# Masked queries of a decoder layer moved from GpSimd to ScalarE, with a new written order on every engine

## The chip, the cores and the metric

One core of one Trainium2 chip runs the whole kernel. The metric is the device time of one execution in microseconds (us), and the number to forecast is the median over the runs of the changed kernel. The engines are called by the profile's names: PE is TensorE (its matmuls), PEld its weight loads, DVE VectorE, ACT ScalarE, POOL GpSimd, SP the engine that issues most DMAs.

## The reference

A decoder layer over x of shape (32, 128, 128) and a context of the same shape, in float32: self-attention, an mLSTM-like cross-attention with 8 heads of 16 columns, and a mixture of 8 experts with the 2 best taken, each followed by x = layernorm(x + branch).

```python
x = layernorm(x + attn(x, Wq, Wk, Wv))
# cross: q = x, k = v = ctx; per head, over s, t of the 128 rows
log_D = tril(cs[s] - cs[t]) + ig[t];  D = exp(log_D - max(log_D))
C = (qh @ kh.T / sqrt(16)) * D
h = C / (max(abs(C.sum(-1)), exp(-max_log_D)) + 1e-6) @ vh;  hn = norm(h) * out_w
x = layernorm(x + hn)
scores = norm of (x @ W_A[e].T) per expert; top 2; softmax of the two scores
y = silu((x @ W_A.T) @ W_B.T) * (x @ W_up.T) @ W_down.T of the chosen experts
x = layernorm(x + weighted sum of y)
```

## The kernel before, in words

The 32 batches go in 8 groups of four (G = 4, a tile is 128 rows by 4 batches by 128 columns). For each group: self-attention ("a" steps), the gates and their running sums ("j"), for each half of the heads of each batch a decay matrix ("m") and a score product ("q"), the product with the values and its transposition ("u"), the head norm and layernorm ("n"), the router's scores ("h"). The groups are joined in four units of 2, 3, 2 and 1 groups. A unit is routed ("r", "w"), its rows are scattered to DRAM by expert ("s"), loaded and transposed ("x"), sent through the experts in blocks of 128 rows ("b" loads the expert's weights, "g" and "d" are the two products, "y" stores), gathered and combined ("f"). The last unit takes no scatter: it runs all experts over its one group ("e", "o").

Each engine's order is written out by hand as a string of letters (ORDER), one letter for each step of a lane; `walk` runs through it and takes the next step of that lane in which the engine has a part. An engine executes strictly in that order: a wait in it holds everything behind it. Semaphores carry the dependences between engines.

The steps around the change. The score product of one batch (L942, on PE) multiplies the context's transpose with a masked query: `qmask` holds for each of four heads the query's transpose with the rows of the other heads set to zero, 128 partitions by 4 heads by 128 columns; the upper and the lower 64 rows serve one half of the heads each. qmask has two buffers; batch i may be written once the score products of batch i-2 have read theirs (the wait `qk_ps(2 * (i - 2) + 1)`). Before, lane "k" of POOL makes it (L709) by one product of x1T with headmask, both broadcast. The other products of 512 columns that POOL makes in this part, each once in a group, are vaug (L688), decay_w (L699) and one half of decay_x (L527). POOL also makes every power -1/2 (rstd L680, L735, hrstd L718), hscale (L725, 256 columns), and the scatters and gathers (L751, L768).

DVE makes, between the rest: f_neg (L1313), the gate chain (L1317 to L1342), the score times decay (cmat, L1361), nrm (L1370 and L1375), hn (L1389) and res2 (L1393) of the head norm. ACT empties most PSUM banks and makes the exponentials: decay (L1145) and hidsq (L1182) both empty the one bank psM, in which PE writes mb (L923, L924) and hidden (L981); probs L1109 is the softmax; y_out (L1217) the last layernorm. ACT, which reads x1T's PSUM bank and writes x1T (L1127), waits from the third group on for the last qmask of the group two before.

```python
"k": [(("qmask", i), "G") for i in range(G)],
```

Of the kernel before, what the change touches and what calls it, by code (L numbers as in the profile page):

```python
# [5 lines left out]
ALU = mybir.AluOpType  # L6
ACT = mybir.ActivationFunctionType
# [21 lines left out]
UNITS = (2, 3, 2, 1)  # L29
LANES = "pilcajvkmqunhrwbsxgdyfeo"  # L30
ORDER = {
    "T": "apaaaapppppapappjpppppppppajqajmaaamamujaumqamumumqumauajqaauauaqqmjmamjmuahumqhumuhaqmjhuamuaahuaum"
         "ajqmqamjumuauqhumqhmahjumuahmqajahuauaqjrmmmmuahuamuqhumqhmuhaamjhaauuaauqjmamamuxmugqjghmauhujmqdhg"
         "umuadghqxmjhuamuamqdmamuguadqguahudmqghamdghxjmdghdgmauhdgdgxujqrdgdgdgdguaxujqdmgmdgmdamgdagaaxuhgd"
         "guadmqdaghdumudhqjmuhaumxqjgguhdgjuqdgxmdgdgdmgmdgxumdgudhqgmduhgdmguhqxmdggdhdgmdghxudgdgurdgdgxqdg"
         "dgduudgxgddggdgdgxdhdgegdgdedexhggedgdgxedgdhdgehdggxedgdedghedgxgedodggedgdgxededgegdgodgxedgdgdedg"
         "eedoeeeoeeeoeeeoeeeeeoo",
    "A": "aaaaapappppppppppppajajmaamaaumuammumunmumauajauaunamamjammuhumhumunhamjhuamuaauhunmaamjamumuuhunmhm"
         "ahumjhuamjaahuunammmamuahuwmuhunmhmuhaamhjaauuaunjamammuxumgghmauhunmjhdumuagdhgxmjhuamunmadmmuguaau"
         "gdhuamdnghmdghxmdghdgmauhdgdgxudgdgdjgdguxunajwdmgmdgmdamgdagaxuagdhgudamdghdumundhmuhuamxgjgdguhunj"  # L40
         "dgxmdgdgdmgmdgxumdgudhgmdufhgdmgunhxmfdggdhdgmdghxudgdgudgdgxdgdgduwudngxgddggdgdgxdhdgegdgddexhgged"
         "gdgxedgdhdghdggxedgdedghedgxgdfdggedfgdgxededwgfgdgdgxedgdgdedgedeeeeeeeeeeefff",
    "V": "pvappppaiaiavjjjqaqvaqqanqqanjqqjnavqnqajnqaqqaqhnhjqjqnhanhqvaqnjqqnanqahqnjhqjhjqhrnrqnaqvnqaqwahn"
         "qqhaqwhnjqhjanvjaqqnanqaqgghjnqqjnqhhqgghjvnqqanqqnggaqnghaqhganhgghrggrggjqqwjgngjqgqwgngngaaggqqag"
         "hnqqahnhqqjfgjggnhgfqfgngqnggffgqqgffffhgfqgqhjngghgnghrggrggqqgwgwngggnggnggeggeehggggefghfgefhggff"
         "gefffghrggeffefggeffgfgfwewgoggoegegggeoeeeoefefofeefefoeefeffoffof",
    "G": "vcccavkkkjkankkvjknknaknkjvnkknankkkjvwnksnssssanskksvsjknnkaknjkvnknknakwkssssjsnsnsksssksvsanfkkff"
         "fjknfnffffkfnwsssssnssnsefffffffffffffewfefefefffefffefefff",
    "S": "lcllllbbbblxxxlbbxbbybbxbbybbxbbybbbbybbbbybbbyxxxbbxbbybbxbbybfbxbfbybbxbbybbxbbybbbbybbbbyxxbbbyxb"
         "bxbbybbxbbybbxbbfybfbbbyfbbbyyfff",  # L50
}


# [34 lines left out]
def decoder_kernel(nc, x, ctx_in, wq, wk, wv, igate_w, igate_b, fgate_w, fgate_b, out_w,  # L88
                   w_a, w_b, w_up, w_down, out):
    B, S, D = x.shape  # L90
# [5 lines left out]
    G = 4  # L96
    N = G * S
    GROUPS = B // G
    HG = 4
# [34 lines left out]
    with ExitStack() as ctx:  # L134
        def sb(name, shape, dt=F32):
            return ctx.enter_context(nc.sbuf_tensor(name, shape, dt))
# [4 lines left out]
        def sem(name):  # L141
            return ctx.enter_context(nc.semaphore(name))

        def stage(name, per=1):
            return Stage(sem(name), per)
# [38 lines left out]
        headmask = sb("headmask", [128, HG])  # L184
# [62 lines left out]
        x1T = [sb(f"x1T{i}", [D, G, S]) for i in range(2)]  # L247
        cT = [sb(f"cT{i}", [D, G, S]) for i in range(2)]
        qmask = sb("qmask", [D, 2, HG, S])
# [113 lines left out]
        const_ready = sem("const_ready")  # L363
# [22 lines left out]
        x1T_ps, x1T_sb = stage("x1T_ps"), stage("x1T_sb")  # L386
# [6 lines left out]
        qmask_out = stage("qmask_out")  # L393
        mb_ps, qk_ps, decay_out, cmat_out = stage("mb_ps"), stage("qk_ps"), stage("decay_out"), stage("cmat_out")
# [56 lines left out]
        def lane(letter):  # L451
# [26 lines left out]
            "k": [(("qmask", i), "G") for i in range(G)],  # L478
            "m": [(("mb", k), "TA") for k in range(HALVES)],
            "q": [(("qk", k), "V" if k % 2 else "TV") for k in range(HALVES)],  # L480
            "u": [((part, b), "TA") for b in range(G) for part in ("u", "uT")],
# [126 lines left out]
        def _(pool):  # L608
# [73 lines left out]
            def ab(g, step):  # L682
                p = g % 2
                if step == "vaug":
                    pool.wait_ge(*vmean_out(g))
                    if g >= 2:
                        pool.wait_ge(*u_ps((g - 1) * HALVES - 1))
                    pool.tensor_tensor(vaug[p][:, :, 0:DH], cin[p][:].rearrange("t b (h d) -> t (b h) d", d=DH),  # L688
                                       vmean[:].unsqueeze(2).to_broadcast([S, GH, DH]),
                                       ALU.subtract).then_inc(vc_out.sem, 1)  # L690
                elif step == "rstd1":
                    rstd(g, mv1, var1, rstd1, mv1_out, var1_out, rstd1_out, x1_out)
                elif step == "spread":
                    pool.wait_ge(*gated(g, "arow2"))
                    if g == 0:
                        pool.wait_ge(rows_ready, 1)
                    if g >= 2:
                        pool.wait_ge(*mb_ps((g - 1) * HALVES - 1))
                    pool.tensor_tensor(decay_w[p][:], arow2[:].bitcast(F32).unsqueeze(1).to_broadcast([4 * GH, G, S]),  # L699
                                       batch_rows[:].unsqueeze(2).to_broadcast([4 * GH, G, S]),  # L700
                                       ALU.mult).then_inc(arows_out.sem, 1)
                    pool.wait_ge(*gated(g, "amax2"))
                    spread_heads(pool, g, 1).then_inc(maxrows1_out.sem, 1)
                elif step[0] == "qmask":
                    i = g * G + step[1]
                    pool.wait_ge(*x1T_sb(g))
                    if i >= 2:
                        pool.wait_ge(*qk_ps(2 * (i - 2) + 1))
                    pool.tensor_tensor(qmask[:, i % 2, :, :], x1T[g % 2][:, step[1], :].unsqueeze(1).to_broadcast([D, HG, S]),  # L709
                                       headmask[:].unsqueeze(2).to_broadcast([D, HG, S]),  # L710
                                       ALU.mult).then_inc(qmask_out.sem, 1)
                elif step[0] == "norm":
                    i = 2 * g + step[1]
                    heads = slice(step[1] * 2 * H, (step[1] + 1) * 2 * H)
                    pool.wait_ge(*hvar_out(i))
                    if i >= 2:
                        pool.wait_ge(*hn_out(i - 2))
                    pool.tensor_tensor(hrstd[:, heads], hvar[:, heads], minushalf[:, 0:2 * H], ALU.pow)\  # L718
                        .then_inc(hrstd_out.sem, 1)
                    pool.wait_ge(*hrstd_out(i))  # L720
                    if i == 0:
                        pool.wait_ge(outw_ready, 1)
                    else:
                        pool.wait_ge(*hn_out(i - 1))
                    pool.tensor_tensor(hscale[:].rearrange("p (b h) d -> p b h d", b=2),  # L725
                                       hrstd[:, heads].rearrange("p (b h) -> p b h", b=2).unsqueeze(3).to_broadcast([S, 2, H, DH]),
                                       outw_s[:].rearrange("p (h d) -> p h d", d=DH).unsqueeze(1).to_broadcast([S, 2, H, DH]),
                                       ALU.mult).then_inc(hscale_out.sem, 1)
                elif step == "rstd2":
                    pool.wait_ge(*mv2_out(2 * g + 1))  # L730
                    if g:
                        pool.wait_ge(*x2_out(g - 1))
                    pool.tensor_tensor(var2[:], mv2[:, :, 1], epsilon[:, 0:G], ALU.add).then_inc(var2_out.sem, 1)
                    pool.wait_ge(*var2_out(g))
                    pool.tensor_tensor(rstd2[:], var2[:], minushalf[:, 0:G], ALU.pow).then_inc(rstd2_out.sem, 1)  # L735
# [335 lines left out]
        def _(act):  # L1071
# [15 lines left out]
            def ab(g, step):  # L1087
# [15 lines left out]
                elif step == "exp":  # L1103
# [4 lines left out]
                    for i in range(G):  # L1108
                        ins = act.activation(probs[:, i, :], psA[1][:, i * S:(i + 1) * S], ACT.Exp,  # L1109
                                             bias=negmax[:, i:i + 1], scale=1.0, accum_out=rowsum[:, i:i + 1])  # L1110
# [17 lines left out]
                elif step == "gates":  # L1128
# [3 lines left out]
                    if g:  # L1132
                        act.wait_ge(*gated(g - 1, "logf"))
                    act.activation(f_ln[:], f_exp[:], ACT.Ln, bias=1.0).then_inc(fln_out.sem, 1)
                elif step == "am":
                    act.wait_ge(*am_ps(g))
                    if g:
# [2 lines left out]
                elif step[0] == "mb":  # L1140
                    i = g * HALVES + step[1]
# [5 lines left out]
                elif step[0] == "u":  # L1147
                    b = step[1]
                    i = g * HALVES + 2 * b
# [4 lines left out]
                elif step[0] == "uT":  # L1154
                    b = step[1]
                    i = g * HALVES + 2 * b
# [5 lines left out]
                elif step[0] == "norm":  # L1162
                    i = 2 * g + step[1]
# [13 lines left out]
                elif step[0] == "hidden":  # L1177
                    i = g * G + step[1]
# [492 lines left out]
```

## Time and profile before

| what | us |
|---|---|
| runs | 496.95, 501.56, 493.89 |
| median of the runs | 496.95 |
| the profiled execution, its own time | 495.58 |
| its span, from the first to the last instruction | 493.8 |
| busy in the span: PE, DVE, POOL, ACT | 400.6, 357.4, 292.0, 244.1 |

The span is what the trace shows; the profiled execution took 1.8 us more than its span. Busy times are sums of instruction durations on one engine. A matmul's end is modelled, and spans on POOL are rough.

### The profile page before, as it was taken

The numbers are of one execution on the slowest core, as the hardware profiler recorded it, in microseconds if no ns is written. First come the engines' busy times: TensorE is split into PE (matmuls) and PEld (weight loads), VectorE is DVE, ScalarE is ACT, GpSimd is POOL, SyncE is SP. The second block draws the span as 40 slices with busy tenths as digits, with TensorE's granted clock in tenths as the row PEclk, the third lists the DMA queues.
The fourth block names the chain that finished last, engine by engine and source line by source line (L and its number), as shares of the span: only waits on it lengthen the run. The fifth ranks groups of instructions, "written<-read, shape, count | busy, mean of one in ns | idle before, by whom it ended". The sixth has DMA issues, their size and how long they took to land. (4 is left out here: it accounts for less than half of the span.)

```text
span 493.8 us, 9063 instructions
## 1 busy us (share of the span) xinstructions
PE 400.6 (81%) x2682; PEld 281.7 (57%) x2706; DVE 357.4 (72%) x1076; ACT 244.1 (49%) x600; POOL 292.0 (59%) x319
## 2 busy tenths in 40 slices
PE   6858869887868879999869987998969889799840
PEld 4735435453434545567748655867857667586530
DVE  1744797798787887988897769988844478875860
ACT  2565464754644655665455635665523533653222
POOL 7241554566398863553588897744582477515771
PEclk9997997999878979999999997999987989899985
DMA  8980101001033012223544542756856757461111
GB/s 196 293 247 1 44 0 44 2 1 44 1 118 106 29 55 65 82 80 124 196 162 145 207 126 96 236 188 228 293 182 228 230 173 261 164 215 33 49 42 43
DMA packets 61361, 62.10 MB, mean 126 GB/s; under 512 B 6640, under 2 KB 49152, under 8 KB 61312
## 3 DMA queue, kind: packets, MB, share of 16 engines
q1 hardware_dynamic: 57728, 54.17, 33.0%
q0 software_dynamic: 3584, 7.35, 5.1%
q8 instruction: 22, 0.36, 0.3%
q14 instruction: 27, 0.22, 0.1%
HBM read 16.34 MB, written 14.88 MB: 63 GB/s over the span
## 5 line engine op out<-in xcount | busy, mean ns | idle before, releaser
L1021 PE MATMUL psG<-xsT,expert_w 128*128 128x128 f32 x616 | 85.9, 287 | 1.0 <-DMA expert_w<-wts 1.0
L1021 PEld LDWEIGHTS psG<-xsT,expert_w 128*128 128x128 f32 x616 | 79.7, 202 | 7.1 <-issue 4.0
L1036 PE MATMUL psT<-expert_w,hidden_rows 128*128 128x128 f32 x308 | 52.8, 296 | 16.4 <-DVE hidden_rows L1618 14.6
L1036 PEld LDWEIGHTS psT<-expert_w,hidden_rows 128*128 128x128 f32 x308 | 43.7, 200 | 38.5 <-DVE hidden_rows L1618 27.6
L709 POOL TENSOR_TENSOR qmask<-x1T,headmask 128x512 f32<-128x512 f32 x32 | 33.7, 1061 | 41.7 <-PE psB L942 29.4
L1145 ACT ACTIVATE decay<-psM 128x512 f32<-128x512 f32 x64 | 38.4, 600 | 36.0 <-PE psM L924 31.8
L718 POOL TENSOR_TENSOR hrstd<-hvar,minushalf 128x16 f32<-128x16 f32 x16 | 46.5, 2907 | 14.8 <-DVE hvar L1381 14.8
L924 PE MATMUL psM<-decay_x,decay_w 128*128 128x512 f32 x64 | 40.8, 638 | 15.0 <-issue 5.8
L1203 ACT ACTIVATE hidden_rows<-psG 128x256 f32<-128x256 f32 x77 | 29.5, 384 | 43.8 <-PE psG L1021 43.2
L1613 DVE SCALAR_TENSOR_TENSOR hidden_rows<-hidden_rows,psG 128x256 f32<-128x256 f32 x77 | 31.9, 414 | 17.6 <-ACT hidden_rows L1203 16.9
L1361 DVE SCALAR_TENSOR_TENSOR cmat<-psB,decay 128x512 f32<-128x512 f32 x52 | 34.5, 685 | 13.5 <-PE psB L942 7.4
L1210 ACT COPY chunk_rows<-psT 128x128 f32<-128x128 f32 x77 | 20.4, 265 | 31.8 <-PE psT L1036 30.9
L981 PE MATMUL psM<-aw,x2T 128*128 128x512 f32 x64 | 34.6, 622 | 1.2 <-ACT decay L1145 1.1
L751 POOL DMA_INDIRECT xs_d<-x,pos_lo x28 | 28.7, 1026 | 10.9 <-issue 6.3
L1618 DVE TENSOR_TENSOR hidden_rows<-hidden_rows,psG 128x256 f32<-128x256 f32 x77 | 32.4, 420 | 2.6
L768 POOL DMA_INDIRECT y_rows<-ys_d,pos_lo x28 | 27.5, 982 | 11.2 <-issue 7.1
L942 PE MATMUL psB<-qmask,cT 64*128 64x512 f32 x104 | 31.2, 678 | 1.3 <-ACT u_sb L1160 1.2
L751 POOL DMA_INDIRECT xs_d<-x,pos_hi x28 | 26.9, 959 | 8.5 <-issue 8.5
L768 POOL DMA_INDIRECT y_rows<-ys_d,pos_hi x28 | 26.8, 956 | 8.5 <-issue 8.5
L1182 ACT ACTIVATE hidsq<-psM 128x512 f32<-128x512 f32 x32 | 19.1, 596 | 19.4 <-PE psM L981 19.3
L1418 DVE TENSOR_REDUCE sc<-hidsq 128x8 f32<-128x512 f32 x32 | 21.7, 679 | 6.9 <-ACT hidsq L1182 6.6
L923 PEld LDWEIGHTS psM<-future,identb 128*128 128x128 bf16 x64 | 6.5, 101 | 31.5 <-issue 12.3
(272 smaller groups left out, 931.2 us busy)
## 6 DMA issues: line engine op xcount, KB each, us to landing
expert_w<-wts SPq DMA_DIRECT2D x77, 384.0 KB, 2.7
chunk_rows<-xs_d SPq DMA_DIRECT2D x17, 256.0 KB
ys_d<-chunk_rows SPq DMA_DIRECT2D x17, 256.0 KB
xs_d<-zeros SPq DMA_DIRECT2D x14, 256.0 KB, 3.9
xin<-in_x SPq DMA_DIRECT2D x8, 256.0 KB, 3.2
cin<-in_ctx SPq DMA_DIRECT2D x8, 256.0 KB, 3.5
out<-y_out SPq DMA_DIRECT2D x8, 256.0 KB, 2.5
chunk_rows<-in_L_ffn_W_down SPq DMA_DIRECT2D x1, 1024.0 KB, 6.9
```

The lines of the kernel that those rows point to most:

```text
L709: pool.tensor_tensor(qmask[:, i % 2, :, :], x1T[g % 2][:, step[1], :].unsqueeze(1).to_broadcast([D, HG, S]), headmask[:].unsqueeze(2).to_b ...
L718: pool.tensor_tensor(hrstd[:, heads], hvar[:, heads], minushalf[:, 0:2 * H], ALU.pow)\
L751: pool.indirect_dma_start(xs_d[u % 2], bass.IndirectOffsetOnAxis(ap=pos[u % 2][:, k:k + 1], axis=0), x2[u % 3][:, k, :], None).then_inc(sc ...
L768: pool.indirect_dma_start(t[:, k, :], None, ys_d[u % 2][0:BLOCKS[u] * 128, :], bass.IndirectOffsetOnAxis(ap=pos[u % 2][:, k:k + 1], axis=0))\
L924: pe.matmul(psM[:], decay_w[p][:, k // 2, :], decay_x[p][:, h0:h0 + HG, :].rearrange("r h s -> r (h s)"), start=False, stop=True).then_inc ...
L981: pe.matmul(psM[:], x2T[:, i, :], aw[:], start=True, stop=True).then_inc(hid_ps.sem, 1)
L1021: ins = pe.matmul(psG[n % 2][:, c0:c0 + S], expert_w[n % AHEAD][:, s * F + f * 128:s * F + (f + 1) * 128], xsT[j % 2][:, i, :], start=True ...
L1036: ins = pe.matmul(psT[:, 0:128], hid[n % 2][:, f * S:(f + 1) * S], expert_w[n % AHEAD][:, 2 * F + f * D:2 * F + (f + 1) * D], start=(f == ...
L1145: act.activation(decay[i % 2][:].rearrange("t h s -> t (h s)"), psM[:], ACT.Exp, scale=-1.0)\
L1361: dve.scalar_tensor_tensor(out=cmat[i % 2][:].rearrange("t h s -> t (h s)"), in0=score_bank(i)[:], scalar=float(DH) ** -0.5, in1=decay[i % ...
L1613: dve.scalar_tensor_tensor(out=silu2[n % 2], in0=tanh[n % 2], scalar=1.0, in1=psG[n % 2][:, 0:F], op0=ALU.add, op1=ALU.mult).then_inc(silu ...
L1618: dve.tensor_tensor(hid[n % 2], silu2[n % 2], psG[n % 2][:, F:2 * F], ALU.mult)\
```

## The change

Lane "k" is given to ACT. A qmask is made by four ACTIVATE instructions of 128 columns in place of one product of 512 on POOL: each is Identity with the head's column of headmask as scale, a number for each partition. The waits are the same; the first qmask waits in addition for const_ready, as headmask is made by POOL. The semaphore is raised once, by the fourth instruction. In all there are 32 instructions fewer on POOL and 128 more on ACT. The order strings of all five engines (T, A, V, G, S for PE, ACT, DVE, POOL, SP) are written anew; the steps of every lane stay the same and keep their order within the lane. By what the change says of itself, the new order was laid out with a lock of the SBUF ports that DVE and POOL share taken into account.

```diff
 ORDER = {
...
-    "A": "aaaaapappppppppppppajajmaamaaumuammumunmumauajauaunamamjammuhumhumunhamjhuamuaauhunmaamjamumuuhunmhm"
...
+    "A": "aaaaaappppppppppapkpkjpkajamammuaamuakmumunmaaukmujaakuunakjkmmamamuuuhunmhmakhkmujhuamaahumunkmamuk"
...
-    "G": "vcccavkkkjkankkvjknknaknkjvnkknankkkjvwnksnssssanskksvsjknnkaknjkvnknknakwkssssjsnsnsksssksvsanfkkff"
...
+    "G": "vcccavjanvjnnanjvnnanjvwnsnsassnsssjsnavnjnvnnanwssssssnjsansssssnfjffvfnfnfffffnwssssssssnnfffffffe"
...
-            "k": [(("qmask", i), "G") for i in range(G)],
+            "k": [(("qmask", i), "A") for i in range(G)],
...
-                elif step[0] == "qmask":
-                    i = g * G + step[1]
-                    pool.wait_ge(*x1T_sb(g))
-                    if i >= 2:
-                        pool.wait_ge(*qk_ps(2 * (i - 2) + 1))
-                    pool.tensor_tensor(qmask[:, i % 2, :, :], x1T[g % 2][:, step[1], :].unsqueeze(1).to_broadcast([D, HG, S]),
-                                       headmask[:].unsqueeze(2).to_broadcast([D, HG, S]),
-                                       ALU.mult).then_inc(qmask_out.sem, 1)
...
+                elif step[0] == "qmask":
+                    i = g * G + step[1]
+                    act.wait_ge(*x1T_sb(g))
+                    if i >= 2:
+                        act.wait_ge(*qk_ps(2 * (i - 2) + 1))
+                    if i == 0:
+                        act.wait_ge(const_ready, 1)
+                    for h in range(HG):
+                        ins = act.activation(qmask[:, i % 2, h, :], x1T[g % 2][:, step[1], :], ACT.Identity,
+                                             scale=headmask[:, h:h + 1])
+                    ins.then_inc(qmask_out.sem, 1)
```

## Rows read from the trace of the kernel before

**Rows 1.** The page: busy time by engine, and the granted clock in 40 slices.

```profile
PE 400.6 (81%) x2682; PEld 281.7 (57%) x2706; DVE 357.4 (72%) x1076; ACT 244.1 (49%) x600; POOL 292.0 (59%) x319
...
PEclk9997997999878979999999997999987989899985
```

**Rows 2.** Windows: stretch, length; PE, PEld, DVE, ACT, POOL busy; clock, DMA share, GB/s.

```profile
30.00:350.00 320.00, 267.79 (x1889) 178.20 (x1910) 256.88 (x756) 176.25 (x435) 197.98 (x180) 0.94 0.30 100
350.00:494.00 144.00, 110.14 (x670) 86.10 (x668) 87.27 (x265) 54.03 (x137) 79.42 (x93) 0.89 0.47 155
```

**Rows 3.** Waits of PE and PEld, 30 to 350 us: total us, times, longest us.

```profile
PE psM L924 <- ACT hidsq L1182: 4.4, 4, 2.2
...
PE psM L923 <- ACT decay L1145: 3.1, 6, 0.7
...
PEld psM L923 <- ACT hidsq L1182: 9.9, 8, 3.0
...
PEld psM L923 <- ACT decay L1145: 6.9, 9, 1.4
...
PEld psA L868 <- ACT probs L1109: 5.3, 5, 2.0
...
PEld psM L981 <- ACT decay L1145: 3.0, 6, 0.8
```

**Rows 4.** Instructions of tile qmask on POOL: ns min/median/max; who waited for the tile's instructions.

```profile
L709 POOL TENSOR_TENSOR qmask<-x1T,headmask x32: 1032/1040/1222, 29.6 to 324.9; 128x512 f32<-128x512 f32 x32
...
  POOL qmask L709: 29.4, 7
```

**Rows 5.** Four forms on DVE by tile: ns min/median/max.

```profile
L1389 DVE TENSOR_TENSOR hn<-u_sb,hscale x16: 415/426/1252, 59.1 to 365.3; 128x256 f32<-128x256 f32 x16
...
L1370 DVE SCALAR_TENSOR_TENSOR nrm<-sum_abs,expm_e x16: 156/174/3001, 54.4 to 356.5; 128x16 f32<-128x16 f32 x16
L1375 DVE TENSOR_TENSOR nrm<-nrm x16: 151/165/2433, 54.9 to 357.0; 128x16 f32<-128x16 f32 x16
...
L1313 DVE SCALAR_TENSOR_TENSOR f_neg<-f_in x8: 278/489/2299, 31.1 to 295.5; 32x128 f32<-32x128 f32 x8
```

**Rows 6.** The same four forms by line: busy us, mean ns, idle before.

```profile
L1389 DVE TENSOR_TENSOR hn<-u_sb,hscale 128x256 f32<-128x256 f32 x16 | 11.9, 746 | 9.8 <-POOL hscale L725 9.7
...
L1370 DVE SCALAR_TENSOR_TENSOR nrm<-sum_abs,expm_e 128x16 f32<-128x16 f32 x16 | 7.9, 492 | 2.3 <-ACT sum_abs L1168 2.2
...
L1375 DVE TENSOR_TENSOR nrm<-nrm 128x16 f32<-128x16 f32 x16 | 6.0, 374 | 0.0
L1313 DVE SCALAR_TENSOR_TENSOR f_neg<-f_in 32x128 f32<-32x128 f32 x8 | 5.9, 734 | 0.3
```

**Rows 7.** Timeline of DVE, then POOL, 120 to 124 us: start, duration.

```profile
120.70 1.25 DVE L1389 TENSOR_TENSOR hn<-u_sb,hscale 128x256 f32<-128x256 f32 x1
...
120.62 2.22 POOL L709 TENSOR_TENSOR qmask<-x1T,headmask 128x512 f32<-128x512 f32 x2
```

**Rows 8.** Timeline of DVE, then POOL, 90 to 94 us.

```profile
91.74 0.28 DVE L1313 SCALAR_TENSOR_TENSOR f_neg<-f_in 32x128 f32<-32x128 f32 x1
...
90.45 2.90 POOL L718 TENSOR_TENSOR hrstd<-hvar,minushalf 128x16 f32<-128x16 f32 x1
```

**Rows 9.** ACT instructions of 128 columns: by line, then a timeline of four in a row.

```profile
L1210 ACT COPY chunk_rows<-psT 128x128 f32<-128x128 f32 x77 | 20.4, 265 | 31.8 <-PE psT L1036 30.9
...
L1217 ACT ACTIVATE y_out<-x,nmr,rstd 128x128 f32<-128x128 f32 x32 | 13.2, 483 | 14.8 <-POOL nmr L780 14.8
...
477.34 1.65 ACT L1217 ACTIVATE y_out<-x,nmr,rstd 128x128 f32<-128x128 f32 x4 [4.89 <-POOL nmr L780]
```

**Rows 10.** Waits of DVE for POOL, 30 to 350 us.

```profile
DVE hn L1389 <- POOL hscale L725: 6.9, 6, 1.8
...
DVE x L1301 <- POOL rstd L680: 3.8, 2, 1.9
...
DVE x L1412 <- POOL rstd L735: 2.4, 3, 1.6
```

More of the change, by code:

```diff
@@ L31 @@
 ORDER = {
[L32 to L37, printed above, removed]
@@ L38 @@
-    "A": "aaaaapappppppppppppajajmaamaaumuammumunmumauajauaunamamjammuhumhumunhamjhuamuaauhunmaamjamumuuhunmhm"
[L39 to L46, printed above, removed]
-    "G": "vcccavkkkjkankkvjknknaknkjvnkknankkkjvwnksnssssanskksvsjknnkaknjkvnknknakwkssssjsnsnsksssksvsanfkkff"
-         "fjknfnffffkfnwsssssnssnsefffffffffffffewfefefefffefffefefff",
@@ L49 @@
-    "S": "lcllllbbbblxxxlbbxbbybbxbbybbxbbybbbbybbbbybbbyxxxbbxbbybbxbbybfbxbfbybbxbbybbxbbybbbbybbbbyxxbbbyxb"
-         "bxbbybbxbbybbxbbfybfbbbyfbbbyyfff",
+    "T": "apaapaapppapappppjpppppappjpqajamamamuamujamqaumumqaaujmuaaquauaqqjmjmmamuauuqhumqhmahjmuahumaahumuq"
+         "maamuqmujaqjahumuhqmahjmuahmuaahquauaqjjramammumuqhumuahqjmahamuauhqamajhuaumammjmuxugqaghjmudhuggmq"
+         "dajhxumuahqdmahuaumqdmagmuamudqgaughudmxqhdgmghdamdghgmdgxhdgdgjujuqrdgdgxdggduaujqaaaadggadxaddggmj"
+         "mdgmduamujhdqmuhujmqhumuhqmxhggudgdgxumdgdqmgdmudgxmgdugqhdgmduhdgxmgdhugdqmghdgdmxghdgdugdugqrdgxdg"
+         "dgududgxgddggdgdxgddggdgddxhggedgdgxedgdhdgehdgxgdeedgghdeedgxghdedggededgxgedgdegdgodgxedgdgedgdede"
+         "oeeoeeeeoeeeoeeeeoeeeoo",
@@ new lines @@
+    "A": "aaaaaappppppppppapkpkjpkajamammuaamuakmumunmaaukmujaakuunakjkmmamamuuuhunmhmakhkmujhuamaahumunkmamuk"
+         "maujahumunhmakhkmjhuamuaahkuunakjaammmumuhumunahkkwmahjumuaahkmaahjuaunmmmmuxugkaghmujhudngmkdaghjxu"
+         "muahkdmahuunmkdmaagmuamudkgughudnmxhdgmghdamkdghgmdgxhdgdguukdgdgxjdgdugwaunjkaaaadggadxddggmmdgmdua"
+         "muhjmdukhujnmkhumuhkmxhggudgdgxunmdgdkmgdmudgxmgdugkhdgmduhdgxmgfdhugndmgfdhgdmxghdgdugdugdgxdgdwgud"
+         "undgxgddggdgdxgddggdgddxhggedgdgxdgdhdgehdgxgdeedgghdedgxghdedggeddwgxgedfdgegdfgdgxfdegdgdgdedeeeee"
+         "eeeeeeeefff",
@@ new lines @@
+    "V": "pvpapppiaiavajjjqqavaqqanaqqnjqqjnaqqnaqqjnanqahvqnjqhjhqhvqnqaqnaqjnaqnahqjnqhjhqhrnarnqaqanqqjavqw"
+         "nhjqwnhjqaqhahjnqaqnavnqqggjjhqqnhggjqnqhhavnqqagnqqngagqnahgqgnhghgghrggrgjgqqwjgngjwaaggangqgqangj"
+         "qqjhjnqqhqnqhhgfgggfnfgqqgfngfngqqgfgfhfggfhfqqggnhggnhgrggrgqqwggwngggggggnggnggeggegfhgfehgfgfefgf"
+         "ghefefgfghrggwewggfffgfgffgeeogegggeoeeeoffefeoeeffeoefeefoefeoffof",
+    "G": "vcccavjanvjnnanjvnnanjvwnsnsassnsssjsnavnjnvnnanwssssssnjsansssssnfjffvfnfnfffffnwssssssssnnfffffffe"
+         "ffffweffffefffefefeffeffeff",
@@ L51 @@
+    "S": "lcllllbbbblxxxlbbxbbybbxbbybbxbbybbbbybbbbybbbyxxxbbxbbybbxbbybbxbfbybfbxbbybbxbbybbbbybbbbyxxbbbyxb"
+         "bxbbybbxbbybbxbbybbbbyfbfbbfyyfff",
 }
```

## The prediction

> **What bounds the kernel now.** I read the page first: over the whole span PE is busy 81% of the time, DVE 72%, POOL 59%, ACT 49% [rows 1]. No engine is full, so the time is set by how the chains across engines interlock, and PE and DVE are the ones with little room. The page's chain of waits reaches back only over the last 16 us, where neither qmask nor its readers stand, so it can't price this change; the windows can. All qmasks are made between 29.6 and 326 us [rows 4]. I cut the span at 30 and at 350 us [rows 2]: in the 320 us between, PE is busy 267.8 (84%), DVE 256.9 (80%), POOL 198.0 (62%), ACT 176.3 (55%). So 52 us of PE idle time in that stretch is the most that a better interlock can give back at a given clock. The 144 us after it and the first 30 hold no qmask: there the change acts through the written order alone.
>
> Then the waits. PE never waits for a qmask: what waited for the tile is a later qmask in POOL's own queue, 29.4 us, held until the score product had freed the buffer [rows 4]. As a supplier qmask is not late. What it does is occupy. The clearest sign is on DVE: its operations with both inputs in SBUF have a fixed length most of the time and then sometimes three to twenty times that. hn takes 415 ns at its shortest and 1252 at its longest, nrm 156 and 3001 [rows 5]. The timeline shows why: hn starts at 120.70, 0.08 us after two qmasks on POOL, and takes 1.25 us, that is, it ends about 0.3 us after the first qmask [rows 7]. DVE was held until POOL's product was through.
>
> **What the change does, part by part.** The sum starts from the profiled execution's own 495.6 us.
>
> *ACT gains 128 instructions of 128 columns.* No row has Identity from SBUF with one operand for each partition. The lower bound is a copy of the same size from PSUM without such operands, 265 ns, so 4 x 0.265 = 1.06 us for a qmask. The upper one is y_out, the same function and shape from SBUF, but with two such operands: four in a row take 1.65 us [rows 9]. I take the middle, 1.35 us, as the new form has one operand of the two: 32 x 1.35 = 43.2 us more of ACT (ends 33.9 and 52.8), which goes from 244 to 287 us, and from 55% to 69% between 30 and 350 us. The cover is ACT's idle time there, 144 us. It is not perfect: PE's waits that ended by ACT (hidsq, decay, probs) sum to 4.4 + 3.1 + 9.9 + 6.9 + 5.3 + 3.0 = 32.6 us [rows 3], against 176.3 us of ACT work, so a microsecond of ACT costs PE about 0.185. I price the added work alike: 43.2 x 0.185 = +8.0 us. The ends are 0, if every qmask falls in idle time, and +52.8, if none does. What stands behind a qmask in ACT's queue is above all the emptying of psM (decay and hidsq): PE can't write the next decay matrix or router product before.
>
> The Trainium skill (ScalarE: Activation LUTs, What ACT_TABLE_LOAD costs) has an ACTIVATE with immediate operands at 186 ns + 0.833 ns a column, 93 ns more for each operand by partition, and 93 ns of overlap back to back; by it a qmask is an estimated 4 x 293 + 93 ns = 1.27 us, and this term 40.6 x 0.185 = +7.5 in place of +8.0. The four y_out in 1.65 us are what it gives for two operands.
>
> *The waits on ACT.* The wait for the score product of batch i-2 now stands in ACT's queue. On POOL it was 29.4 us of idle time in 7 waits [rows 4], with little behind it that was due. Walked side by side, the new strings of PE and ACT have, at some 20 of the 32 qmasks, the last step common to both ahead of k directly before that product in PE's string, and the next common one behind it: ACT comes to the wait just as PE comes to the product, and what stands behind it in ACT's queue isn't ready earlier. So I take this at nothing. If PE is late there, ACT stands for as long, with decay and hidsq of the other chains behind it, and that adds to the slower rival. The wait for const_ready is over long before the first qmask at 29.6 us. Nothing else is added: the scale column is read in place, and neither SP's nor POOL's DMAs change.
>
> *DVE gets back the time in which qmask held it.* Mean less shortest, times count [rows 5, 6]: hn (746 - 415) x 16 = 5.3 us, nrm 5.4, its square 3.6, f_neg (734 - 278) x 8 = 3.6; together 17.9 us. Other two-input forms are held too, so this is a floor for the sum of such time. Of POOL's products with 512 columns, the kernel makes 32 qmasks and 8 each of vaug, decay_w and decay_x, so qmask has 32 of 56, 57%: 10.2 us. How much lies on the path? These operations sit in serial chains (head norm to x2 to router; gates to decay), and DVE is busy 80% of the time there, so a delay is hard to make up; but PE's direct waits are fewer than DVE's idle time would give. Between one half and the 80% I take two thirds: -6.8 us. Ends: 0 (another engine is then late) and -10.2.
>
> *The order laid out with the lock in it.* What remains is 17.9 - 10.2 = 7.7 us of holding by vaug, decay_w and decay_x. An order that counts it can set DVE's two-input work beside POOL's powers and DMAs. I take three quarters as avoidable, and two thirds of that on the path: -3.9 us. Ends: -7.7, and +10 for an order that is worse in the real machine than the old one, 2% of the span being what the three runs of before spread (494 to 502) with one and the same order.
>
> That the powers are a safe place is seen in the rows: f_neg at 91.74 us takes its shortest time, 0.28 us, in the middle of a power on POOL that runs from 90.45 for 2.90 us [rows 8]. The Trainium skill (SBUF — State Buffer, SBUF: two separate sides) says otherwise by its letter: a GpSimd operation that reads SBUF holds the shared pair for the whole instruction, against a DVE operation with two SBUF inputs. The hn beside qmask agrees, the f_neg beside the power doesn't. By the rule the 16 head-norm powers (46.4 us) would hold DVE too, qmask's share would fall to 33.3 of 105 us, 32%, or 5.7 us, and the two terms would be -3.8 and -6.1 in place of -6.8 and -3.9: a sum of -3.0 us. I go by the rows.
>
> *POOL's queue is shorter by 33.3 us* (32 x 1.04). DVE waits for hscale and the two rstd 6.9 + 3.8 + 2.4 = 13.1 us between 30 and 350 us [rows 10]. qmask is 17% of POOL's busy time there, so 2.2 us of it could be queueing behind one; half on the path: -1.1 us (ends 0 and -13.1).
>
> *The clock.* In 13 of the 40 slices the granted clock is below full [rows 1], 0.94 over the stretch [rows 2]. Nothing in the change acts on it directly; I count nothing and leave some 5 us either way in the range.
>
> **Sum:** +8.0 - 6.8 - 3.9 - 1.1 = -3.8 us, so 491.8 us against the profiled 495.6. The median of the runs is 0.28% above that execution (496.95 to 495.58), so on its level 493.2 us.
>
> **Rivals.**
>
> *ACT's queue becomes the bound (slower).* Place: psM. Each qmask blocks ACT for 1.35 us, decay and hidsq come late, PE stands. For it: psM is one bank that PE and ACT fill and empty by turns, and the six waits on ACT are PE's largest there [rows 3]. Against: ACT would still be idle 31% of the stretch. The gains sum to 11.8 us, so it decides from a share of 11.8 / 43.2 = 27% on the path. At one half: 21.6 - 11.8 = +9.8, or 506.8 us on the median's level.
>
> *The holding of DVE was the true bound (much faster).* For it: single holdings reach 2 to 3 us, in the most serial chains. If all 17.9 us go and are on the path, with 2.2 from POOL, and ACT costs only a tenth, 4.3 us: -15.8 us, or 481.2. Against: 52 us of PE idle time have many other causes, and three products in each group still remain to hold DVE.
>
> *The holding only moves (the change doesn't do what it says).* The strict orders meet the real machine elsewhere, DVE runs into vaug, decay_w and decay_x about as often as into qmask. Then the second term is halved, the third and the fourth are nothing: +8.0 - 3.4 = +4.6, or 501.6 us. For it: POOL's longest holdings in nrm (3.0 us) are more than two qmasks long, so several products in a row. Against: 32 products of 56 are really gone.
>
> **How the numbers follow.** The forecast, within some 5 us of 493.2, has 0.42; ACT's queue 0.20; the large gain 0.20; the moved holding 0.18. About 2% either way, 487.0 and 506.9 us, is what a measurement of this kernel can tell from no change. Under 487.0 lie most of the large gain and a little of the forecast: 0.24. Over 506.9 lie half of the slower rival and a little of the moved holding: 0.13. Within: 0.63. The range runs from a little below the large gain's 481.2 to the slower rival's 506.8: 480 to 507. The forecast's own range is 488 to 498.
>
> **What would show it.** Right: qmask on ACT near 1.35 us for four, ACT near 287 us busy, POOL near 259; hn's mean near its 415 ns, and the four forms' excess under 8 us; DVE busy less by 10 us or more; PE's waits on decay and hidsq up by a few us. PE's idle time between 30 and 350 us near 48. Wrong: an excess of the four forms that stays near 17.9; waits of PE on ACT that go up by over 12 us; a PE wait that ends by a qmask; or a difference that arises after 350 us, where only the order acts.

## The result and the profile after

The changed kernel takes 471.43 us (median of 3 runs, 468.72 to 472.56) against 496.95 us: ratio 0.951, interval 0.939 to 0.962. A second measurement, on another chip, gave 470.21 us, ratio 0.947 (0.938 to 0.956). Forecast were 493.2 us and a range of 480 to 507. The direction was right; the gain is 25.5 us where 3.8 were forecast, nearly seven times as much, and the time lies outside the range.

The page of the changed kernel answers to [rows 1]:

```profile
PE 392.7 (83%) x2706; PEld 274.0 (58%) x2706; DVE 335.7 (71%) x1076; ACT 279.3 (59%) x728; POOL 258.0 (55%) x287
...
PEclk9997999999989989999999979999998799999995
```

DVE is busy 21.7 us less, POOL 34.0 less, ACT 35.2 more. The span fell by 23.1 us, from 493.8 to 470.7. PE's busy time fell by 7.9 us of that (with all 2706 matmul records here against 2682 before, so the true fall is larger), for the same matmuls, as the granted clock is 0.956 in the mean, 0.926 before. The other 15.2 us are idle time of PE.

The windows answer to [rows 2]; columns as there:

```profile
30.00:350.00 320.00, 275.04 (x2000) 184.50 (x2001) 243.67 (x785) 215.56 (x573) 173.76 (x158) 0.97 0.34 112
350.00:471.00 121.00, 94.63 (x572) 72.11 (x570) 77.48 (x234) 47.78 (x119) 70.26 (x83) 0.91 0.48 155
```

In the first 350 us PE gets through more (2001 weight loads between 30 and 350 us, 1910 before), and what is left behind 350 us is shorter by 23 us. The marks by group, in us (the end of ACT's copy of x2T for group 0 to 7, then of the last hidsq of group 7, of the 77th expert block, and of the last y_out):

```
           g0     g1     g2     g3     g4     g5     g6     g7    hidsq  block  y_out
before    82.4  115.1  150.5  189.7  221.6  274.6  321.1  374.8  411.4  448.5  486.0
after     79.1  111.0  145.7  179.9  213.5  268.4  309.7  369.2  398.1  424.2  463.0
```

The lead is 3 to 10 us up to group 4, 13 when the last hidsq is through, and 11 more are gained between it and the last expert block. The last qmask of the changed kernel starts at 309 us.

On DVE the four forms of [rows 5, 6], by tile (ns min/median/max) and by line (busy, mean ns):

```profile
L1393 DVE TENSOR_TENSOR hn<-u_sb,hscale x16: 403/424/993, 56.6 to 360.8; 128x256 f32<-128x256 f32 x16
...
L1317 DVE SCALAR_TENSOR_TENSOR f_neg<-f_in x8: 278/278/280, 27.7 to 267.6; 32x128 f32<-32x128 f32 x8
```

```profile
L1393 DVE TENSOR_TENSOR hn<-u_sb,hscale 128x256 f32<-128x256 f32 x16 | 7.7, 482 | 5.1 <-POOL hscale L718 5.1
...
L1374 DVE SCALAR_TENSOR_TENSOR nrm<-sum_abs,expm_e 128x16 f32<-128x16 f32 x16 | 3.6, 226 | 1.5 <-ACT sum_abs L1172 1.3
...
L1379 DVE TENSOR_TENSOR nrm<-nrm 128x16 f32<-128x16 f32 x16 | 2.6, 164 | 0.0
L1317 DVE SCALAR_TENSOR_TENSOR f_neg<-f_in 32x128 f32<-32x128 f32 x8 | 2.2, 278 | 0.3
```

Their excess over the shortest time was 17.9 us; it is (482 - 403) x 16 = 1.3 us for hn, 1.1 for nrm (shortest 158), 0.1 and 0 for the others, 2.5 us in all.

A qmask on ACT, from the timeline of ACT; start and duration:

```profile
61.82 1.27 ACT L1136 ACTIVATE qmask<-x1T,headmask 128x128 f32<-128x128 f32 x4
```

It takes 1.27 us, where 1.35 were taken from the middle of the two bounds of [rows 9]. The figure worked out from the Trainium skill (ScalarE: Activation LUTs, What ACT_TABLE_LOAD costs) was 1.27 us, and this row agrees.

The waits of PE and PEld on ACT between 30 and 350 us answer to [rows 3]:

```profile
PE psM L916 <- ACT hidsq L1186: 3.4, 4, 1.2
PE psM L916 <- ACT decay L1149: 2.7, 5, 0.7
```

```profile
PEld psM L916 <- ACT hidsq L1186: 8.4, 9, 2.0
PEld psM L916 <- ACT decay L1149: 6.6, 10, 1.4
PEld psM L974 <- ACT decay L1149: 6.1, 9, 1.7
PEld psA L861 <- ACT probs L1102: 5.3, 5, 2.3
```

The sum of these six is 32.5 us, against 32.6 before, although ACT does 39.3 us more work in that stretch. They didn't rise in proportion to ACT's work, as the prediction's share assumed. The six are not the whole: PE's own wait of L974 for decay, not among them, is 5.4 us now. Over all lines PE waited 18.3 us on ACT in that stretch before and 22.4 now.

### The profile page after: what moved, and what is told of

Read it like the earlier page. It is cut to its first block, busy times and chain, and to the rows that moved or that the text cites. A ratio compares the mean times of both kernels' runs of the same rounds, so it can differ in the third digit from the quotient of the medians.

```text
span 470.7 us, 9184 instructions
## 1 busy us (share of the span) xinstructions
PE 392.7 (83%) x2706; PEld 274.0 (58%) x2706; DVE 335.7 (71%) x1076; ACT 279.3 (59%) x728; POOL 258.0 (55%) x287
## 4 chain that ended last, share of the span: by engine, by line
PE 51%; DVE 17%; ACT 12%; issue 9%; POOL 5%; SPq 3%; DMA 2%; ACTq 0%; DVEq 0%; POOLq 0%
PE psG L1014 9%; PE psT L1029 5%; PE psB L935 5%; PE psM L974 4%; POOL xs_d L744 3%; DVE cmat L1365 3%; ACT qmask L1136 3%; PE psM L1057 3%; PE psB L1045 3%; PE psM L916 2%; PE psA L1045 2%; PE psB L945 2%; PE psM L917 2%; ACT decay L1149 2%; DMA cin<-in_ctx 2%
## 5 line engine op out<-in xcount | busy, mean ns | idle before, releaser
L1014 PE MATMUL psG<-xsT,expert_w 128*128 128x128 f32 x616 | 82.0, 279 | 0.3 <-ACT xsT L1200 0.3
L1014 PEld LDWEIGHTS psG<-xsT,expert_w 128*128 128x128 f32 x616 | 76.3, 195 | 3.9 <-issue 2.4
L1029 PE MATMUL psT<-expert_w,hidden_rows 128*128 128x128 f32 x308 | 51.5, 290 | 12.3 <-DVE hidden_rows L1622 9.6
L1029 PEld LDWEIGHTS psT<-expert_w,hidden_rows 128*128 128x128 f32 x308 | 42.5, 194 | 32.2 <-DVE hidden_rows L1622 20.0
L1365 DVE SCALAR_TENSOR_TENSOR cmat<-psB,decay 128x512 f32<-128x512 f32 x52 | 34.6, 684 | 22.8 <-PE psB L935 13.2
L1136 ACT ACTIVATE qmask<-x1T,headmask 128x128 f32<-128x128 f32 x128 | 40.7, 393 | 12.7 <-PE psB L935 11.4
L974 PE MATMUL psM<-aw,x2T 128*128 128x512 f32 x64 | 36.2, 649 | 5.5 <-ACT decay L1149 5.4
L761 POOL DMA_INDIRECT y_rows<-ys_d,pos_lo x28 | 27.4, 977 | 22.0 <-DMA ys_d<-chunk_rows 15.6
L917 PE MATMUL psM<-decay_x,decay_w 128*128 128x512 f32 x64 | 39.1, 612 | 0.0
L916 PE MATMUL psM<-future,identb 128*128 128x512 bf16 x64 | 25.8, 403 | 9.2 <-ACT hidsq L1186 3.4
L700 POOL TENSOR_TENSOR decay_w<-arow,batch_rows 128x512 fp32r<-128x512 f32 x8 | 8.5, 1062 | 34.0 <-DVE arow L1336 34.0
```

The source lines that it names most:

```text
L761: pool.indirect_dma_start(t[:, k, :], None, ys_d[u % 2][0:BLOCKS[u] * 128, :], bass.IndirectOffsetOnAxis(ap=pos[u % 2][:, k:k + 1], axis=0))\
L916: pe.matmul(psM[:], identb[:], future[:].rearrange("t h s -> t (h s)"), start=True, stop=False)
L917: pe.matmul(psM[:], decay_w[p][:, k // 2, :], decay_x[p][:, h0:h0 + HG, :].rearrange("r h s -> r (h s)"), start=False, stop=True).then_inc ...
L974: pe.matmul(psM[:], x2T[:, i, :], aw[:], start=True, stop=True).then_inc(hid_ps.sem, 1)
L1014: ins = pe.matmul(psG[n % 2][:, c0:c0 + S], expert_w[n % AHEAD][:, s * F + f * 128:s * F + (f + 1) * 128], xsT[j % 2][:, i, :], start=True ...
L1029: ins = pe.matmul(psT[:, 0:128], hid[n % 2][:, f * S:(f + 1) * S], expert_w[n % AHEAD][:, 2 * F + f * D:2 * F + (f + 1) * D], start=(f == ...
```

## The experiments

Every time is a median of the kernel named; every ratio is to runs of the kernel before on the same chip, with its 95% interval. "New" and "old" order are those of after and of before. The order strings in the diffs are cut short; the full ones run over the whole kernel.

**Who makes qmask, and which order.** The two halves of the change, each alone. e1_old_order_act (the first of 32 letters k in ACT's string shown):

```diff
-    "A": "aaaaapappppppppppppajajmaamaaumuammumunmumauajauaunamam
+    "A": "aaaaapappppppppppppakkjkajmaamaaumuamkmumunmumaukakjauau
-    "G": "vcccavkkkjkankkvjknknaknkjvnkk
+    "G": "vcccavjanvjnnanjvnnanjvwnsnsss
-            "k": [(("qmask", i), "G") for i in range(G)],
+            "k": [(("qmask", i), "A") for i in range(G)],
```

> The old orders of PE, DVE and SP unchanged; qmask made by ACT as in the changed kernel, each of the 32 put into ACT's old order where POOL began it in the profiled run of before; POOL's old order without them. Theory 'move' (the gain before 340 us comes from POOL's products no longer holding DVE): 10 to 14 us under before, some 483 to 487. Theory 'order' (the gain is the new order; moving alone trades DVE's time for ACT's): within 4 us of before or slower, 493 to 502. In both, the four held forms on DVE (hn, nrm, its square, f_neg) lose over half of their 17.9 us of excess, and nothing is won behind 350 us.

Measured: 489.84 us, 0.989 (0.985 to 0.994), between the ranges of the two theories.

e2_new_order_pool:

```diff
-    "G": "vcccavjanvjnnanjvnnanjvwnsnsass
+    "G": "vcccavkkkjkankkvjkknnankkjvknkn
-            "k": [(("qmask", i), "A") for i in range(G)],
+            "k": [(("qmask", i), "G") for i in range(G)],
```

> The new orders of PE, DVE and SP unchanged; qmask made by POOL in one product as before, each of the 32 put into POOL's new order where ACT began it in the profiled run of after. Theory 'move': most of the 14 us before 340 us is lost again, 481 to 487. Theory 'order': it keeps most of the gain, 471 to 477. A third, that order and place only work together (the order was laid out for ACT's qmask and so meets the holding anywhere): over 487.

Measured: 474.69 us, 0.959 (0.952 to 0.967). With the old order the move is worth some 4 to 5 us; with the new order and qmask left on POOL 4.1% is gained, some 20 us. This is the range of theory "order"; the move comes on top. Nor can the new order's gain be, in the main, holding that it avoids. The page of e2 against [rows 1], then hn, the first of the four forms:

```profile
PE 389.8 (83%) x2681; PEld 271.9 (58%) x2706; DVE 349.4 (74%) x1076; ACT 244.1 (52%) x600; POOL 291.6 (62%) x319
```

```profile
L1389 DVE TENSOR_TENSOR hn<-u_sb,hscale 128x256 f32<-128x256 f32 x16 | 11.3, 704 | 9.2 <-POOL hscale L725 9.1
```

hn's mean is 704 ns, nearly the 746 of before. Over all four forms, each above its own shortest time, the excess is 11.3 us where before had 17.9, and DVE is busy 8.0 us less. So the order does avoid some holding, but even if every microsecond of it were on the path, that would be 8 of the 20 us. In e1 it is the other way round: DVE 338.0 us busy, 19.4 less than before, excess 4.7 us, and only 4.4 us gained. What PE waited for each engine between 30 and 350 us, summed over its lines, in us:

```
kernel                       on DVE   on ACT   idle in all
before                        25.0     18.3      51.6
e1, old order, qmask on ACT   14.2     25.3      46.3
e2, new order, qmask on POOL  23.8     22.2      48.5
after                         20.8     22.4      44.6
```

In the old order the move takes 10.8 us from PE's waits on DVE and adds 7.0 to those on ACT. In the new order, from e2 to after, it takes 3.0 from the first and adds 0.2 to the second. (The places of qmask in e1 and e2 are mine, taken from a trace; no order was laid out anew for them.)

**The tail.** e3_tail_old and e4_tail_new exchange the order behind 335 and 350 us on all engines at once. POOL's string in e4:

```diff
-fjknfnffffkfnwsssssnssnsefffffffffffffewfefefefffefffefefff
+fjknfnffffkfnwssssssssnnfffffffeffffweffffefffefefeffeffeff
```

> The changed kernel, but all steps that had not begun at 335 us of its profiled run (all qmasks are made by then) follow in the relative order of before, on all five engines. Theory 'the last 10 us of gain come from the order of the tail': 480 to 483. Rival 'they come from what the earlier part leaves done' (fewer blocks left when the last unit starts): 471 to 475.

Measured: 483.04 us, 0.973 (0.964 to 0.983).

> The kernel before, but all steps that had not begun at 350 us of its profiled run follow in the relative order of after, on all five engines; qmask stays on POOL. Theory 'order of the tail': 485 to 489. Rival 'what the earlier part leaves': 494 to 499.

Measured: 484.40 us, 0.977 (0.969 to 0.984). Both say that the order of the tail alone is worth 10 to 13 us, about half of the whole gain. Holding has no part in it: e4's DVE is busy 356.3 us, 1.1 less than before, with hn's mean at 745 ns. Windows of before and of e4 for the same stretch:

```profile
380.00:410.00 30.00, 26.73 (x157) 19.95 (x158) 18.56 (x48) 12.97 (x33) 17.24 (x18) 0.94 0.65 217
410.00:440.00 30.00, 26.63 (x175) 21.84 (x173) 24.66 (x83) 15.24 (x41) 15.89 (x23) 0.94 0.62 209
```

```profile
380.00:410.00 30.00, 29.65 (x177) 23.34 (x176) 19.96 (x53) 14.12 (x34) 20.22 (x21) 0.91 0.71 232
410.00:440.00 30.00, 29.56 (x201) 23.74 (x200) 21.83 (x79) 17.45 (x48) 13.17 (x21) 1.00 0.61 201
```

Before is first. PE is idle 6.6 of these 60 us in before and 0.8 in e4, and e4 gets 376 weight loads done in place of 331. The place of part of it can be read from PE's waits behind 350 us, before first, then e4. The wait is that of an expert's second product for DVE's hidden rows:

```profile
PE psT L1036 <- DVE hidden_rows L1618: 11.3, 6, 3.6
```

```profile
PE psT L1036 <- DVE hidden_rows L1618: 6.3, 7, 3.2
```

The changed kernel has 5.9 us there, e3 with its old tail 12.3. This wait follows the tail's order; what in the order shortens it isn't shown.

**The price of holding DVE.** e5_hold and e6_power put 32 operations into POOL's queue of the changed kernel that nobody reads:

```diff
+                elif step[0] == "spare":
...
+                    pool.tensor_tensor(spare[:], zeros[:], headmask[:].unsqueeze(2).to_broadcast([D, HG, S]),
+                                       ALU.mult).then_inc(spare_out.sem, 1)
```

and in e6_power, in place of the product:

```diff
+                    pool.tensor_tensor(spare[:, 0, 0:G], epsilon[:, 0:G], minushalf[:, 0:G],
+                                       ALU.pow).then_inc(spare_out.sem, 1)
```

> The changed kernel (qmask made by ACT), and beside it POOL makes 32 products of 512 columns that nobody reads, from constants into a tile that is free by then, each where ACT begins a qmask and with the same waits. The DVE-holding of before comes back without its use: the excess of DVE's two-input forms rises by 10 to 15 us. The prediction's price (two thirds on the path): 7 us or more over the changed kernel, so 477 to 482. Rival, that holding DVE is mostly absorbed: 471 to 474.

Measured: 478.28 us, 0.965 (0.959 to 0.972).

> As e5_hold, but each of the 32 is a power of 4 columns, which occupies POOL for about the same 1.04 us and did not hold DVE in the rows of before. It is the control: POOL's queue gets as long, DVE is not held. If POOL's queueing is worth nothing: 469 to 473; by the prediction's price of the queue +1 us. e5_hold less e6_power is the price of the holding alone.

Measured: 475.40 us, 0.957 (0.950 to 0.965). Their pages, e5 first:

```profile
PE 394.0 (83%) x2706; PEld 273.9 (58%) x2706; DVE 345.2 (73%) x1076; ACT 279.9 (59%) x728; POOL 291.4 (61%) x319
```

```profile
PE 393.0 (83%) x2706; PEld 274.6 (58%) x2706; DVE 334.9 (71%) x1076; ACT 279.3 (59%) x728; POOL 291.0 (61%) x319
```

POOL is equally busy in both, DVE is busy 10.3 us longer beside the products, and the time differs by 2.9 us. By these medians a microsecond of DVE's busy time costs an estimated 0.3 us in this order; with 4 runs each (477.46 to 480.53 and 473.81 to 477.39 us) that could be near nothing or near 0.6. Against the expectations, e5 alone is where the prediction's price put it, but the control e6 stands 4 to 5 us over the changed kernel by medians, more than was expected. The intervals of e6 and of the changed kernel overlap too. The spare steps also carry qmask's waits, so POOL stands before them as well as working on them; the 4 to 5 us are not the price of busy time alone.

**The price of ACT's time.** e7_act_twice and e16_act_plus_1 add four instructions, and one, behind each qmask; e18_act_minus_1 takes one away:

```diff
+                    for h in range(HG):
+                        ins = act.activation(spare[:, h, :], x1T[g % 2][:, step[1], :], ACT.Identity,
+                                             scale=headmask[:, h:h + 1])
+                    ins.then_inc(spare_out.sem, 1)
```

with range(1) in e16. In e18 the fourth head's columns stay unwritten in all but the first two qmasks, so e18 doesn't compute the reference and serves for its time only:

```diff
-                    for h in range(HG):
+                    for h in range(HG if i < 2 else HG - 1):
```

> The changed kernel, and behind each qmask ACT makes the same four instructions again into a tile that nobody reads: some 35 to 40 us more of ACT in the same places (and one more wait on its own queue each time). The prediction's price, 0.185 of it on the path: +6.5 to +8 us, 477 to 480. The rival that ACT's queue becomes the bound (a half on the path): 488 or more. If ACT's idle time hides it: under 474.

Measured: 507.30 us, 1.022 (1.016 to 1.028).

> As e7_act_twice, but one instruction of 128 columns more per qmask in place of four: some 10 us more of ACT. e7 cost 36 us for 39.9 us of ACT. If ACT's idle time hides a first part and the bound sets in later: under 2 us over the changed kernel, 470 to 473. If each microsecond put there counts nearly in full: +9 us, 479 to 481. By the prediction's price of 0.185: +2 us.

Measured: 477.71 us, 0.964 (0.959 to 0.970).

> The changed kernel with the fourth head's instruction left out of every qmask but the first two, so the score products use stale rows for that head (it leaves out a quarter of the masking): some 9 us less of ACT. e16 cost 7 us for 12.5 us more. If the price holds downwards as well: 5 us under the changed kernel, 464 to 467. If ACT's slack begins at the present load: 469 to 472.

Measured: 471.94 us, 0.955 (0.948 to 0.961). By ACT's busy time on the four pages:

```
kernel    ACT busy us   median us
e18          272.0        471.9
after        279.3        471.4 (again: 470.2)
e16          287.6        477.7
e7           315.0        507.3
```

From 272.0 to 279.3 us, the change's own load, ACT's time costs nothing that is seen. From there on 8.3 us more cost 6 to 8, and the next 27.4 cost 29.6. (The 32 instructions that e16 adds overlap their neighbours, so they raise the busy time by 8.3 us, less than the 12.5 that the next expectation counted. e7 and e16 also have one more wait in ACT's queue per qmask; in neither trace does ACT stand idle before an added instruction.) PE's waits on ACT between 30 and 350 us go along: 22.4 us in after, 30.2 in e16, 53.2 in e7. No constant share fits: 0.185 is too much below and four to six times too little above.

**Where in the order.** e11_new_to_165 and e15_new_to_60 use the new order on all engines up to a time and that of e1 behind it (the start of ACT's string):

```diff
-    "A": "aaaaapappppppppppppakkjkajmaamaaumuamkmumunmumaukakjau
+    "A": "aaaaaappppppppppapkpkjpkajamammuaamuakmumunmaaukmujaak
```

> qmask on ACT; all steps that began before 165 us of the changed kernel's profiled run in the new order, all others in the relative order of e1_old_order_act. e1 (old throughout) had 489.8 us, e3 (new up to 335 us) 483.0. If the early gain is spread evenly over the order, about 487; if it is made in the first two groups (the x1T of group 0 is 3.4 us earlier in the trace of after than of before), 484; if it is made behind 165 us, 490.

Measured: 482.06 us, 0.969 (0.960 to 0.978).

> As e11_new_to_165, but the new order only for the steps that began before 60 us. e1 (old throughout) 489.8, e11 482.1. If the 3 us that group 0 is earlier is what is carried through: 486 to 487; if groups 1 and 2 make the gain: 489 to 490; if the first 60 us hold all of it: 482.

Measured: 487.59 us, 0.985 (0.981 to 0.990). From e1's 489.8 us the first 60 us of the new order give 2.3 and those up to 165 another 5.5, more than was expected for the best case. Those from 165 to 335 give nothing (e3: 483.0), and the tail the last 12. These runs are from different chips; by the ratios, each on its own chip, the steps are 0.989, 0.985, 0.969, 0.973 and 0.951, which says the same in the main. e12_after_again, with no edit, is the comparison for these:

> The changed kernel itself, unchanged, on the same chip as the others of this call, so that the differences of a few us can be read against it: 470 to 474.

Measured: 470.21 us. e17_new_from_400 cuts the tail once more:

```diff
-fjknfnffffkfnwsssssnssnsefffffffffffffewfefefefffefffefefff
+fjknfnffffkfnwsssssnssnsefffffffffffffweffffefffefefeffeffeff
```

> The kernel before, in the new relative order from 400 us of its profiled run on, in place of 350 us as in e4_tail_new (484.4 us). In the trace the tail loses most between the 63rd and the 70th expert block (409 to 432 us before, 393 to 409 after). If the order behind 400 us is the cause: 484 to 488. If it is set up by what happens from 350 to 400 us (scatters, the start of the gathers and of the dense steps): 493 to 497.

Measured: 489.47 us, 0.989 (0.980 to 0.997). The ratio falls 1.1% under before, where e4's falls 2.3%: about half of the tail's gain is made behind 400 us and the rest from 350 to 400. The runs of e17 spread over 7 us, so this split is rough. PE's wait for hidden rows behind 350 us is still 10.3 us in e17.

**One part of the tail alone.** Four attempts to name the step. e8_scatter_first:

```diff
-fjknfnffffkfnwsssssnssnsefffffffffffffewfefefefffefffefefff
+fjknfnffffkfnwssssssssnnefffffffffffffewfefefefffefffefefff
```

> The kernel before with one stretch of POOL's order changed: the second head norm and the rstd2 of group 7, which stand between the eight scatters of the third unit (behind the fifth and the seventh), follow behind the eighth. In the trace of before the scatters end at 374.2 us, with 5.0 us of those powers and scales between them. Theory 'the tail gains as its scatters are not interrupted': 490 to 492. Rival 'they are not on the path, the tail's gain has another cause (how many steps of the last unit stand ahead of the last expert blocks)': within 1.5 us of before. Later norm work could also cost up to 5 us, as group 7's own chain waits.

Measured: 506.48 us, 1.020 (1.010 to 1.029), some 10 us slower, where 0 to 5 were thought possible. Waits of DVE, then of PE, in e8 between 350 and 400 us:

```profile
DVE hn L1389 <- POOL hscale L725: 9.9, 1, 9.9
```

```profile
PE psT L1036 <- DVE hidden_rows L1618: 11.8, 3, 10.7
```

DVE's order has hn of group 7 ahead of the next expert block. hscale is now behind three more scatters and DVE stands 9.9 us at hn, 2.8 before; PE stands 10.7 us in one piece behind it. The new order has the same scatters first, and e4 waits only 2.4 us there: its DVE begins that hn at 373.8 us, before's at 365.3.

e9_dense_later (on PE, ACT, DVE and POOL; PE's tail shown) and e10_tail_pool_sp (POOL's and SP's strings of e4, the other three of before):

```diff
-gxgedodggedgdgxededgegdgodgxedgdgdedgeedoeeeoeeeoeeeoeeeeeoo
+gdedggedegdgexddeggdgodgexdgdgeddegdeoeeoeeeeoeeeoeeeeoeeeoo
```

> The kernel before; only the steps of the last unit's experts (letters e and o) are moved on PE, ACT, DVE and POOL, to where they stand in the new order relative to the expert blocks, scatters and gathers. On PE 15 gate and up steps and 1 down stand ahead of the last expert block, in place of 18 and 2; on POOL the first product stands behind the seventh gather of unit 1, not ahead of the first. Theory 'the tail's gain is that the blocks are not held up by dense steps': 8 to 11 us of gain, 483 to 489. Rival 'it is the rest of the tail's order': within 3 us of before.

Measured: 506.86 us, 1.020 (1.010 to 1.030). It was expected to gain 8 to 11 us, or to change nothing.

> The kernel before, with only POOL's and SP's order taken from the new one from 350 us on; PE, ACT and DVE keep theirs. Theory 'dense steps later on PE, ACT and DVE': no gain, within 3 us of before or slower, since POOL's first product comes behind seven gathers while the others expect it early. Rival 'POOL's order of gathers and scatters makes the tail': most of 10 us.

Measured: 515.06 us, 1.036 (1.027 to 1.046). It has e8's wait as well: DVE stands 10.1 us at hn.

e13_up1_early and e14_up1_late move one letter of POOL's string, in before and in after:

```diff
-efffffffffffffewf
+effffffffefffffwf
...
-nnfffffffeffffweff
+nnfffffffeffffwffe
```

> The kernel before with one letter of POOL's order moved: the last unit's second product (all up, expert 1), which in the trace of before is ready from DVE's side at 409 us but stands behind the last four gathers of unit 1 and a rstd3, and starts at 421, goes behind the eighth gather. Theory 'the tail loses since dense steps wait behind POOL's gathers and expert blocks wait behind those dense steps': 5 to 9 us under before, 487 to 491. Rival 'DVE's combines, that the gathers feed, hold the blocks': the later gathers cost as much as the product gains, within 2 us of before.

Measured: 497.70 us, 1.003 (0.997 to 1.008).

> The reverse in the changed kernel: the same product, which there starts at 401 us ahead of the last gather, goes behind that gather and the first rstd3, as in the order of before; some 5 us later. Theory as above: 3 to 6 us over the changed kernel, 474 to 477. Rival: within 2 us of it.

Measured: 471.02 us, 0.954 (0.948 to 0.960). No difference either way: that theory fell, as e9's had.

## Why the prediction was wrong

- **The bound and where the time could go.** PE's idle time of 52 us between 30 and 350 us was named as the most that could come back there. It came down to 45 us, while PE did more work in that stretch. But the last 144 us were given no term, "there the change acts through the written order alone", and about half of the gain lies there (e3, e4). The prediction had itself named a difference that arises after 350 us as a sign that it is wrong.
- **"The order laid out with the lock in it": -3.9 us, ends -7.7 and +10.** This step failed. Measured with qmask still on POOL: some -20 us (e2). The term was sized by what DVE's holding could give back, as if a new order could change nothing else. In e2 DVE is busy only 8.0 us less, and e4 gains 10 to 13 us with DVE's holding as before. Every engine's string was new, from the first steps to the last; such a change is bounded by the idle time of PE over the whole span (93 us) and by its clock, not by one kind of stall.
- **ACT: +8.0 us.** The size of a qmask was right within 6% (1.27 us for 1.35). The share on the path is no constant. In the old order the term was about right: PE's waits on ACT rose by 7.0 us (e1). In the new order they rose by 0.2 (e2 to after), the last 7 us of the load cost nothing that is seen (e18), and the next 8 cost almost their whole length (e16). The slower rival named psM as the place and 27% as the deciding share; ACT's queue does become the bound, but only above the changed kernel's load, within the next 8 us.
- **The waits on ACT: nothing.** ACT stood 11.4 us in 14 waits, the longest 1.5, for the score product ahead of a qmask. As PE's waits on ACT are the same in e2, which has no qmask on ACT, no cost of it is seen in the new order.
- **DVE's holding: -6.8 us.** The mechanism is right, and both factors were off. The move alone takes the four forms' excess from 17.9 to 4.7 us, 13.2 and not 10.2, and all of DVE's busy time down by 19.4 (e1). The share on the path depends on the order: PE's waits on DVE fell by 10.8 us for these 19.4 in the old order, but by 3.0 for 13.7 in the new one (e2 to after), near the 0.3 estimated from e5 and e6. Two thirds is near the first and too much for the second.
- **POOL's queue: -1.1 us.** Perhaps too small: e6 stands 4 to 5 us over the changed kernel for the same 33 us, in the new order, but with overlapping intervals and with added waits.
- **Without the order** the terms of the prediction sum to +8.0 - 6.8 - 1.1 = +0.1 us. The move alone measured -4.4 us by medians (e1), and its interval (0.985 to 0.994) lies below 1. So these three terms together were 4 to 5 us too dear.
- **The clock** was given nothing and 5 us either way. It rose from 0.926 to 0.956 in the mean and with it PE's busy time fell by 8 us or more. In e2 the mean is 0.966, in e1 0.932: it follows the order, not who makes qmask. What share of the gain is cause and what is consequence of a PE that waits less wasn't separated.
- **What is still open.** Why the new order of the tail is better is not traced to a step. It is the order of all engines together from 350 us on (e4), about half of it from 400 us on (e17), it goes with a PE that waits about 5 us less for DVE's hidden rows, and each part of it taken alone lost 10 to 19 us or changed nothing (e8, e9, e10, e13). What the first 165 us of the new order do better isn't traced either. Nor was it tried what an order laid out anew without the lock would give with the same qmask on ACT; so it isn't shown that counting the lock is what made this order good. The changed kernel is the fastest of all that ran and compute the reference; e14 equals it within the intervals.

## What to carry to other kernels

When a change replaces the written order of all engines, price it by PE's idle time and clock over the whole span, the stretches that the named edit doesn't touch included, and give it a range as wide. A step moved in one engine's string can cost more than it frees, as the other engines' strings expect it elsewhere (e8: DVE's wait at hn went from 2.8 to 9.9 us for 5 us of POOL work moved), and it can change nothing (e13, e14): look first at where the other strings meet the step. The share of added or removed work that lands on the path is no constant, and it changes with the order: find the load at which the slack ends by running one dose more and one less, in the order that will be used.

## What was unexpected in the hardware

A power of 4 columns on POOL leaves DVE's two-input operations alone and a product of 512 columns doesn't. 32 more products made DVE busy 345.2 us and 32 powers 334.9, at the same busy time of POOL (e5, e6), where the changed kernel without either has 335.7. [rows 7, 8] showed it for single instructions, there with a power of 16 columns; here it stands for the sum.
